# The stretch between attention and expert layers of a gated cross-attention block, rewritten

## The diff under test

- The loops end after 65 steps instead of 67. What the last two steps did for batches 62 and 63 stands behind the loop, and the last weighing, projection, ranks and logits use other PSUM banks (`LAST_SUMS`, `LAST_PROJ`, `LAST_RANKS`, `LAST_LOGITS`), so that they no longer wait for the residual of the batch before.
- Five row stores stand before the last roots and ten behind them (thirteen stood behind them).
- One padding block is written as soon as the lists exist, four by SyncE and four by ScalarE's queue when the last counts are known (`pads_known`); all nine were written by SyncE behind `tables_ready`.
- The copies of transposed weights stand elsewhere among the last quads, two of them behind the tables.
- TensorE runs 36 and 20 products of 128x512 into bank 7 that nothing reads, around the last two weight transposes.

```diff
+LAST_SUMS, LAST_PROJ, LAST_RANKS, LAST_LOGITS = 4, 5, 0, 1
+SP_PADS = 4
...
             sp.wait_ge(lists_ready, 1)
-            sp.wait_ge(tables_ready, 1)
-            for e in range(NE):
+            sp.dma_start(A["rows"][E * REGION:E * REGION + P, :], padding[:]).then_inc(pads_out, 16)
+            sp.wait_ge(pads_known, 1)
+            for e in range(SP_PADS):
                 row = sp.value_load(pad_row_i[0:1, e:e + 1], min_val=0, max_val=E * REGION)
                 sp.dma_start(A["rows"][bass.ds(row, P), :], padding[:]).then_inc(pads_out, 16)
-
+            sp.wait_ge(tables_ready, 1)
             for k in range(PAYS):
                 sp.wait_ge(sorted_out[k], 16 * B // PAYS)
             sp.wait_ge(pads_out, 16 * NE)
...
-            for b in range(B + 3):
+            for b in range(B + 1):
                 q, j = b // QB, b % QB
...
+            for b in range(B - 4 * QB + 1, B - 3 * QB + 2):
+                store_rows(b)
             root(NQ - 1, 0)
             root(NQ - 1, 1)
-            for b in range(B - 4 * QB + 3, B):
+            for b in range(B - 3 * QB + 2, B):
                 store_rows(b)
...
             def normalise(b):
+                bank = 7 if b < B - 1 else LAST_SUMS
                 dve.wait_ge(pv_done, b + 1)
-                nc.vector.reciprocal(rinv[:], PS[:, 7, P:2 * P]).then_inc(rinv_done, 1)
+                nc.vector.reciprocal(rinv[:], PS[:, bank, P:2 * P]).then_inc(rinv_done, 1)
...
-            finish_rows(NQ - 3)
-            for e in (0, 1, 2):
-                keep_wT(e)
-            for q, bank, copies in ((NQ - 2, 7, (3, 4)), (NQ - 1, 1, (7, 8))):
+            read_ranks(NQ - 3, LAST_RANKS)
+            take_place(NQ - 3)
+            finish_rows(NQ - 3)
+            normalise(B - 1)
+            residual(B - 2)
+            aggregate(B - 2)
+            residual(B - 1)
+            aggregate(B - 1)
+            for q, between, behind in ((NQ - 2, (0,), (1, 2, 3, 4, 5)), (NQ - 1, (6,), ())):
                 dve.wait_ge(logits_done, q - (NQ - 3))
-                best_logit(q, bank)
+                best_logit(q, LAST_LOGITS)
                 mark_equals(q)
                 choose(q)
-                for e in copies:
+                for e in between:
                     keep_wT(e)
-                read_ranks(q, 0 if q == NQ - 2 else 7)
+                read_ranks(q, LAST_RANKS)
+                if q == NQ - 1:
+                    nc.vector.tensor_copy(pad_row_i[:, 0:E], free_row[:, 0]).then_inc(pads_known, 1)
                 take_place(q)
                 finish_rows(q)
-                if q == NQ - 2:
-                    for e in (5, 6):
-                        keep_wT(e)
+                for e in behind:
+                    keep_wT(e)
...
-            step(nc.vector.tensor_scalar(tile_row[:], tile_f[:], float(E * REGION), None, ALU.min))
-
-            nc.vector.tensor_copy(pad_row_i[:, E:NE], region0[:, E:NE])
-            step(nc.vector.tensor_copy(pad_row_i[:, 0:E], free_row[:, 0]), tables_ready)
+            step(nc.vector.tensor_scalar(tile_row[:], tile_f[:], float(E * REGION), None, ALU.min), tables_ready)
+
+            for e in (7, 8):
+                keep_wT(e)
...
             exp_logits(NQ - 1)
+            act.wait_ge(pads_known, 1)
+            for e in range(SP_PADS, E):
+                row = act.value_load(pad_row_i[0:1, e:e + 1], min_val=0, max_val=E * REGION)
+                act.dma_start(A["rows"][bass.ds(row, P), :], padding[:]).then_inc(pads_out, 16)
...
             def weigh(b):
+                bank = 7 if b < B - 1 else LAST_SUMS
                 pe.wait_ge(exp_done, 2 * b + 2)
-                ge(pe, o_ready, b)
-                ge(pe, x1_done, b)
+                if b < B - 1:
+                    ge(pe, o_ready, b)
+                    ge(pe, x1_done, b)
...
             transpose_h(NQ - 2)
-            for e in (0, 1, 2):
-                transpose_weights(e)
+            rank_rows(NQ - 3, LAST_RANKS).then_inc(ranks_psum, 1)
+            weigh(B - 1)
+            project(B - 2)
             pe.wait_ge(hT_copied, NQ - 1)
-            pe.wait_ge(x1_done, B)
-            pe.wait_ge(top_ready, NQ - 2)
-            logits(7).then_inc(logits_done, 1)
-            for e in (3, 4):
-                transpose_weights(e)
-            rank_rows(NQ - 2, 0).then_inc(ranks_psum, 1)
-            for e in (5, 6):
+            logits(LAST_LOGITS).then_inc(logits_done, 1)
+            project(B - 1)
+            transpose_weights(0)
+            rank_rows(NQ - 2, LAST_RANKS).then_inc(ranks_psum, 1)
+            for e in (1, 2, 3, 4):
                 transpose_weights(e)
             transpose_h(NQ - 1)
+            transpose_weights(5)
             pe.wait_ge(hT_copied, NQ)
-            logits(1).then_inc(logits_done, 1)
+            logits(LAST_LOGITS).then_inc(logits_done, 1)
+            transpose_weights(6)
+            rank_rows(NQ - 1, LAST_RANKS).then_inc(ranks_psum, 1)
+            keep_busy(36, 7)
             for e in (7, 8):
                 transpose_weights(e)
-            rank_rows(NQ - 1, 7).then_inc(ranks_psum, 1)
+            keep_busy(20, 7)
```

More of the change, by code:

```diff
@@ L220, in build @@
         sorted_out = [sem(f"sorted_out{k}") for k in range(PAYS)]
+        pads_known = sem("pads_known")
         pads_out, carried = sem("pads_out"), sem("carried")
@@ L556, in normalise @@
             def normalise(b):
+                bank = 7 if b < B - 1 else LAST_SUMS
                 dve.wait_ge(pv_done, b + 1)
-                nc.vector.reciprocal(rinv[:], PS[:, 7, P:2 * P]).then_inc(rinv_done, 1)
+                nc.vector.reciprocal(rinv[:], PS[:, bank, P:2 * P]).then_inc(rinv_done, 1)
                 dve.wait_ge(rinv_done, b + 1)
                 ge(dve, proj_done, b)
-                nc.vector.tensor_tensor(oT[:], PS[:, 7, 0:P], rinv[:], ALU.mult).then_inc(o_ready, 1)
+                nc.vector.tensor_tensor(oT[:], PS[:, bank, 0:P], rinv[:], ALU.mult).then_inc(o_ready, 1)
             def residual(b):
@@ L566, in residual @@
                 xb = X[:, b, 0:D]
-                nc.vector.tensor_tensor(xb, xb, PS[:, 7, 2 * P:3 * P], ALU.add).then_inc(x1_done, 1)
+                nc.vector.tensor_tensor(xb, xb, PS[:, 7 if b < B - 1 else LAST_PROJ, 2 * P:3 * P], ALU.add).then_inc(x1_done, 1)
                 dve.wait_ge(x1_done, b + 1)
@@ L646, in keep_wT @@
                 nc.vector.tensor_copy(W2T[:, e], PS[:, 3 + 2 * (e % 2), 0:F]).then_inc(wT_copied, 1)
-            for t in range(B + 3):
+            for t in range(B + 1):
                 if t < B:
@@ L682, in _ @@
                     take_place(q)
+                if t == B:
+                    choose(q)
                 if t == QUANT:
@@ L904, in scale_w2 @@
                 nc.scalar.activation(w2n[:, e], w2n[:, e], ACT.Identity, scale=wabs2[:, e:e + 1]).then_inc(w2_scaled, 1)
-            for t in range(B + 3):
+            for t in range(B + 1):
                 q, j = t // QB, t % QB
-                if 2 <= t < B + 2:
+                if t >= 2:
                     exps(t - 2, 0)
@@ L935, in _ @@
                     scale_w2(t - QUANT - 2 * NE - 2)
+            make_h(NQ - 2, 0)
+            make_h(NQ - 2, 1)
+            exps(B - 1, 0)
+            exp_logits(NQ - 3)
             copy_h(NQ - 2)
@@ L987, in _, with keep_busy @@
         def _(pe):
-            def keep_busy(n):
+            def keep_busy(n, bank=3):
                 for _ in range(n):
-                    nc.tensor.matmul(PS[:, 3, :], onesb[:], onesb[:].unsqueeze(1).broadcast_to([P, BANK // P, P]),
+                    nc.tensor.matmul(PS[:, bank, :], onesb[:], onesb[:].unsqueeze(1).broadcast_to([P, BANK // P, P]),
                                      start=True, stop=True)
@@ L1079, in weigh @@
                         for g in range(G):
-                            ins = nc.tensor.matmul(PS[g * GR:(g + 1) * GR, 7, col:col + P], w[:, c, :] if col else w[:, c, g, :],
+                            ins = nc.tensor.matmul(PS[g * GR:(g + 1) * GR, bank, col:col + P], w[:, c, :] if col else w[:, c, g, :],
                                                    PT[:, b % 2, g, c * P:(c + 1) * P], start=c == 0, stop=c == CH - 1,
@@ L1101, in project @@
             def project(b, logits_of=None, ranks_of=None):
+                bank = 7 if b < B - 1 else LAST_PROJ
                 pe.wait_ge(o_ready, b + 1)
-                ge(pe, x1_done, b)
+                if b < B - 1:
+                    ge(pe, x1_done, b)
                 if b == 0:
                     pe.wait_ge(bo_ready, 1)
-                nc.tensor.matmul(PS[:, 7, 2 * P:2 * P + D], oT[:], WVO[:], start=True, stop=False)
-                ins = nc.tensor.matmul(PS[:, 7, 2 * P:2 * P + D], onesb[:], bo3[:], start=False, stop=True)
+                nc.tensor.matmul(PS[:, bank, 2 * P:2 * P + D], oT[:], WVO[:], start=True, stop=False)
+                ins = nc.tensor.matmul(PS[:, bank, 2 * P:2 * P + D], onesb[:], bo3[:], start=False, stop=True)
                 if logits_of is not None:
```

(2 more changed lines are left out.)

## The computation

```python
# x: (64, 128, 128); ctx: (64, 77, 128); 16 heads of 8; 8 experts of width 256
q, k, v = layernorm(x) by Wq, ctx by Wk, ctx by Wv        # per head, 8x8 weights
score = softmax(where(mask == 0, -1e20, q @ k.T) / sqrt(8))
x = x + tanh(g_xattn) * ((score @ v) @ Wo.T + bo)

h = layernorm(layernorm(x)) * gamma + beta                # the second norm with gamma and beta
probs = softmax(h @ router_w.T)                            # 8 experts
top_idx, top_prob = argmax(probs), max(probs)              # one expert for each token
shared = silu(h @ q(sw1)) @ q(sw2)                         # q: weights made ternary, with a scale per row
routed = silu(h @ q(ew1[top_idx])) @ q(ew2[top_idx]) * top_prob
out = x + tanh(g_ffn) * (shared + routed)
```

## Where the time went without the edit

| | kernel before |
|---|---|
| time, median of 3 | 615.35 us |
| profiled execution: own time, span | 613.96 us, 612.2 us |
| mean granted TensorE clock | 0.941 |
| PE busy | 531.8 us (87%) |
| PEld (weight loads) busy | 442.1 us (72%) |
| DVE busy | 432.9 us (71%) |
| ACT busy | 307.3 us (50%) |
| POOL busy | 346.1 us (57%) |

### Its profile

The page is one execution under the profiler, slowest core; times in us unless marked ns, Lnnn a source line. Parts: engine busy times, 40 slices in busy tenths (PEclk is TensorE's granted clock), DMA queues, the critical chain, the costliest instruction groups (busy, mean ns, idle before and its releaser), DMA issues.

```text
span 612.2 us, 21949 instructions
## 1 busy us (share of the span) xinstructions
PE 531.8 (87%) x8237; PEld 442.1 (72%) x8238; DVE 432.9 (71%) x1254; ACT 307.3 (50%) x672; POOL 346.1 (57%) x777
## 2 busy tenths in 40 slices
PE   3769999999999999999999999996009899899882
PEld 1347778888888888888888888775009788888882
DVE  3579666777888888787676767767617677777771
ACT  1425455555555556656555555343007666666661
POOL 7642544456567576576576666664503555565654
PEclk8669999999999999999999999999558999999997
DMA  6801340120120220220220210000121222222210
GB/s 177 222 2 35 99 131 26 32 63 25 54 69 11 69 67 13 67 60 19 67 58 19 64 50 20 20 20 15 55 56 40 64 70 66 66 70 70 62 54 13
DMA packets 53577, 34.60 MB, mean 57 GB/s; under 512 B 6034, under 2 KB 50910, under 8 KB 53488
## 3 DMA queue, kind: packets, MB, share of 16 engines
q1 hardware_dynamic: 47680, 24.65, 15.0%
q0 software_dynamic: 4352, 8.53, 4.2%
q10 hardware_dynamic: 1456, 0.19, 0.2%
HBM read 24.22 MB, written 9.65 MB: 55 GB/s over the span
## 4 chain that ended last, share of the span: by engine, by line
PE 55%; issue 19%; POOL 11%; DVE 8%; DMA 3%; SPq 2%; ACT 1%; POOLq 1%; ACTq 0%; DVEq 0%
PE PS L1080 13%; POOL out L459 8%; PE PS L1052 8%; PE PS L1035 7%; PE PS L1065 7%; PE PS L1022 5%; PE PS L1107 4%; PE PS L1124 2%; DMA ctxp<-in_ctx 2%; DVE nm L552 2%; DVE st L486 2%; PE PS L1016 1%; PE PS L1043 1%; PE PS L1119 1%; POOL carrier L449 1%
## 5 line engine op out<-in xcount | busy, mean ns | idle before, releaser
L878 ACT ACTIVATE shared<-PS 104x768 f32<-104x768 f32 x128 | 103.7, 810 | 88.1 <-PE PS L1065 88.0
L552 DVE TENSOR_REDUCE nm<-PS 128x8 f32<-128x616 f32 x128 | 102.3, 799 | 39.5 <-PE PS L1035 28.7
L1052 PE MATMUL PS<-xT,kbd 32*104 32x128 f32 x1536 | 117.9, 285 | 0.0
L1035 PE MATMUL PS<-kbd,xT 32*128 32x308 f32 x512 | 103.8, 482 | 0.0
L459 POOL DMA_INDIRECT out<-res,tin x72 | 75.0, 1042 | 30.2 <-issue 30.2
L1052 PEld LDWEIGHTS PS<-xT,kbd 32*104 32x104 f32 x1536 | 90.8, 167 | 0.1
L559 DVE RECIPROCAL rinv<-PS 128x128 f32<-128x128 f32 x64 | 61.3, 958 | 28.2 <-PE PS L1080 27.3
L393 POOL CAST nm<-nm 128x16 bf16<-128x16 f32 x64 | 13.3, 207 | 120.2 <-DVE nm L552 115.2
L422 POOL DMA_INDIRECT rows<-X,pos_i x64 | 66.7, 1042 | 16.7 <-issue 8.3
L1065 PEld LDWEIGHTS PS<-moving,pairsel 128*104 128x104 bf16 x768 | 56.3, 128 | 15.2 <-issue 12.5
L1065 PE MATMUL PS<-moving,pairsel 128*104 128x128 bf16 x768 | 66.9, 224 | 0.0
(11 more groups left out here) (206 smaller groups left out, 1088.9 us busy)
## 6 DMA issues: line engine op xcount, KB each, us to landing
ctxq<-in_ctx SPq DMA_DIRECT2D x32, 154.0 KB
tin<-rows SPq DMA_DIRECT2D x72, 66.0 KB, 1.9
X<-in_x SPq DMA_DIRECT2D x8, 512.0 KB, 6.9
ctxp<-in_ctx SPq DMA_DIRECT2D x16, 154.0 KB
ctxq<-in_ctx SPq DMA_DIRECT2D x16, 104.0 KB
ctxq<-in_ctx SPq DMA_DIRECT2D x16, 102.0 KB
out<-res,tin POOLq DMA_INDIRECT x72, 2.4
w2n<-in_ew SPq DMA_DIRECT2D x1, 1024.0 KB, 6.1
```

The costliest lines, as they stand in the source:

```text
L552: nc.vector.tensor_reduce(nm[:, b % 2, 2 * u * GH:2 * (u + 1) * GH].rearrange("p (g i) -> p g i", g=2), PS[:, 0:2, 0:GK].rearrange("p g (i ...
L878: nc.scalar.activation(PT[:, b % 2, 2 * u:2 * u + 2, :], PS[0:CR, 2 + 2 * u:4 + 2 * u, 0:CH * P], ACT.Exp, scale=float(1.0 / np.sqrt(HD))) ...
L1035: ins = nc.tensor.matmul(PS[:, v, 0:GK].rearrange("p (i k) -> p i k", k=SK), xT[r, q % 2, j * P:(j + 1) * P], kbd[r, q % 2, j, :, 0:SK], s ...
L1052: nc.tensor.matmul(PS[0:CR, 2 + g, c * P:(c + 1) * P], kbd[r, q % 2, j].rearrange("p i k -> p (i k)")[:, c * CR:(c + 1) * CR], xT[r, q % 2 ...
```

## On the chip

Change in run time: -2.8%.

The kernel after took 597.97 us (median of 4 runs, 596.84 to 600.62) against 615.57 us before (median of 4, 614.8 to 616.57): a ratio of 0.9719, 95% interval 0.9684 to 0.9754, or 17.6 us less. The profiled execution took 596.84 us, its span is 595.0 us.

A forecast was written before the change was run, and what follows sets the result against it. The prediction took a chain of waits between attention and the second stack's first tile as the bound. Earlier fetch (about 13.5 us) plus full clock (about 1.5 us) took 15 us off 615.35, giving 600.4 us, between 596 and 606.

The forecast's parts named there:

- a chain of waits in which no engine is busy: Between attention and the second layer stack's first tile: places, tables, nine paddings (9.14 us of issue), then fetch at 451.80 us.
- Paddings issued in some 4 us on two queues: Before the last places: about four paddings per queue, 4 x 1.02 us issue, some 2 us landing, inside 7 us of tables.
- Fetch at 438 instead of 451.8 us: First tile of the second layer stack: fetch starts about 1 us behind the tables, about 13.5 us gained.
- The tables forward by an estimated 2 us, to 437 us: End of attention: last products in free banks and places taken earlier bring the tables forward, estimated 2 us.
- The row stores no longer the end: Behind the last roots: ten stores, not thirteen, 1.28 us each; four after the last places, some 5 us plus landing.
- TensorE kept at full clock, worth 1.5 us: Second stage's first two tiles: their products save about 1.5 us at full clock; before, granted clock was 0.56.
- The sum, 15 us off to 600.4 us: Whole kernel: earlier fetch about 13.5 us plus full clock about 1.5 us, off 615.35 us.
- The rival: Before first tile: half-clock fillers, about 0.5 us each, end near 456 us; about 617 us; chance of slower 0.04.

## Looking back

### Why the prediction was right, and where its terms were not

The main cause is that the nine padding writes (128 rows each, behind the experts' tokens) left the chain between the tables, which say which expert each tile belongs to, and the first fetch of a tile. With the paddings behind the tables again, on one queue, and no fillers, but all else new, the kernel took 611.82 us; with the paddings early on two queues, still without fillers, 600.55 us: 11.3 us of the 17.6. Moved alone into the kernel before, they gave 604.36 us, 11.2 us off. The new order of products, places and row stores gave 3.7 us alone, and the two add up: 15.0 us together. The trace shows the same: before, the fetch of the first tile began 12.3 us behind the end of the tables, now 0.76 us. How the paddings' part divides between the early start and the second queue was not run. An estimate from the rows: eight paddings at 1.02 us on one queue from 430.4 us on, and 2.0 us from there to the fetch as before, would let the fetch begin near 440.6 us, 2.3 us later than it did.

The prediction called the stretch a chain of waits in which no engine is busy. For the 14.7 us from the end of the row stores, 440.1 us, to the first tile that was so; from 430 to 440 us VectorE was busy for 8.7 of 10 us, and the tables that it made then are what holds the fetch now.

- Paddings issued in some 4 us on two queues and landed inside the time of the tables: right. They were issued from 430.3 to 434.4 us, and the tables ended at 437.55 us.
- Fetch at 438 instead of 451.8 us, called 13.5 us earlier (the two figures differ by 13.8): right. It began at 438.31 us, 13.5 us earlier.
- The tables forward by an estimated 2 us, to 437 us: right in size, 437.55 against 439.53 us. Half clock cost some of it: TensorE took 1.88 us for the eight products of the last quad's logits, 1.06 us before, and VectorE stood waiting for them.
- The row stores no longer the end, because ten instead of thirteen stand behind the last roots: right, and needed. With thirteen behind them again the last store held the fetch until 440.10 us, 3.0 us behind the tables, and the time was 600.45 us against 597.97, a difference within the scatter of two occasions.
- TensorE kept at full clock, worth 1.5 us: the step that failed. The clock was not kept. It fell to 0.50 near 420 us, ahead of the fillers, and they brought it back, early enough in one profiled execution (9.9 us between first tile and first sum, 11.9 before) and too late in another (11.9 again). That the first of these shows 2.0 us, close to the term, is luck. Side by side on one chip the medians were 598.28 us with fillers and 599.32 without, which is no shown difference. What the fillers are worth in the median stays open: between nothing and some 2.6 us by the medians measured.
- The sum, 15 us off to 600.4 us, against 17.6 us measured: the missing 2.6 us are not in the stretch up to the first tile, where 13.4 us were found. Between the two profiled executions they lie behind it: 0.5 us more than forecast up to the first sum, and 1.8 us from the first to the last of the 36 sums, 134.1 us before and 132.3 after. The 1.8 us are scatter: the change does not touch that part, the kernel after itself took 135.3 us for it in another execution, and the kernel before with only its paddings moved took 132.2. Which part of the 2.6 us between the medians is scatter and which the fillers is not shown.
- The rival, TensorE falling to half clock before the fillers so that they hold the first tile and the time goes to 617 us: its condition came true in both profiled executions of the kernel after, its price did not. The fillers do not stay slow: the clock came back while they ran, 36 of them took 9.0 and 10.3 us instead of the some 18 us of the rival, and the first tile waited 0.4 us longer than before in one execution (1.15 us from take-up to transposition, 0.75 before) and 1.8 us in the other (2.6).

### What to carry to other kernels

Where a stage starts only when several things have arrived, list the end of each of them: here paddings, row stores and tables, in this order from last to first. Taking the last one away gains only up to the next (the stores at first, then the tables), so the second in the list has to be shortened in the same change. Small writes whose address depends on little can go as soon as that little is known, and two issuing queues halve what is issue and not transfer: eight paddings took 4.0 us on two, nine 9.1 us on one. Fillers that are to hold the clock stand in front of the real work in TensorE's order. When the clock came back late here they delayed that work, and over all runs their gain was not shown, so a count of fillers has to be judged by the late case too.

### What the runs showed of the hardware

- The granted clock fell from 1.00 to 0.50 near 420 us in the kernel after. TensorE had been busy for 2.92 us of the 5 us from 415 to 420, with pauses of 1.7 and 1.5 us near 417 and 420 us. In the kernel before it was busy for 2.65, 3.46 and 3.36 us in the three stretches of 5 us from 415 to 430, with pauses of 1.4 and 1.7 us near 416 and 420 us, and the clock stayed at 1.00. What sets the difference these rows do not tell.
- When the clock returns differs between executions of the same kernel: some 2 us behind the first filler in one (0.93 over 430 to 435 us), some 5 us behind it in the other (0.53). The Trainium skill, "TensorE: Matmul & The Clock Gate", Part 1, says of the number of slow products ahead of the rise that it varies from run to run; these two profiles agree.
- A long row of indirect row stores slows at its end. Of thirteen behind the roots the first ten took about 0.96 us each (the very first 1.03), the eleventh and twelfth 1.09 and 1.52 us before, and 1.09 and 1.51 us with thirteen in the kernel after, where the paddings had been issued earlier; the thirteenth took 0.98 us in both. With ten behind the roots all after the first took 0.96 us. With the paddings alone moved, the ninth, 1.28 us, was slow as well. The cause is open.
